# Hybrid FFN and banded-attention kernel: where GpSimd's reciprocal root of the layer norm stands in its step

**Trace summary.** One profiled execution on the slowest core, in us unless ns is written; L12 is line 12 of the kernel. 1 busy time (PEld: TensorE's weight loads), 2 busy tenths in 40 slices (PEclk: granted clock), 3 DMA queues, 4 the chain that ended last, 5 costly groups with the idle time before them and its releaser, 6 DMA issues. The chain is left out here.

```text
span 1602.3 us, 46976 instructions
## 1 busy us (share of the span) xinstructions
PE 1492.1 (93%) x16866; PEld 1142.8 (71%) x16866; DVE 1402.0 (88%) x3859; ACT 1324.3 (83%) x2442; POOL 1141.7 (71%) x911
## 2 busy tenths in 40 slices
PE   5999978899999999999999999999999999779998
PEld 4888745577777677766767777767776777668887
DVE  5999668999999999999999999999998999857885
ACT  5999768888888888888888888888888888749996
POOL 4665367778787887878787878787888777623443
PEclk8999989999999999999999999999999999979999
DMA  5232338899999999999999999999999998962331
GB/s 213 93 123 92 103 68 141 163 175 175 182 176 173 172 171 172 176 180 177 171 174 169 169 183 178 173 178 176 168 166 172 173 164 163 173 148 83 107 108 67
DMA packets 729886, 247.94 MB, mean 155 GB/s; under 512 B 689588, under 2 KB 716472, under 8 KB 729656
## 3 DMA queue, kind: packets, MB, share of 16 engines
q1 hardware_dynamic: 711816, 228.93, 75.8%
q10 hardware_dynamic: 17840, 16.00, 3.7%
HBM read 47.73 MB, written 25.17 MB: 45 GB/s over the span
## 5 line engine op out<-in xcount | busy, mean ns | idle before, releaser
L1302 DVE CUSTOM_DVE_ANT_0 at_prob<-banks,at_masks,pre_s_scale 128x256 f32<-128x256 f32 (+1 forms) x1024 | 421.2, 472 | 27.8 <-PE banks L1733 10.9
L1465 ACT ACTIVATE at_prob<-at_prob,at_top 128x256 f32<-128x256 f32 (+1 forms) x1024 | 428.3, 490 | 15.9 <-DVE at_top L1302 13.4
L1314 DVE TENSOR_TENSOR at_halves<-at_prob,at_halves 128x1024 f16<-128x1024 f32 (+1 forms) x256 | 330.7, 1292 | 3.1 <-ACT at_halves L1474 3.1
L1618 PE MATMUL banks<-at_xt,pre_w_h 128*128 128x512 f16 x1024 | 297.1, 382 | 12.1 <-ACT at_v_l L1493 9.1
L1733 PE MATMUL banks<-at_kt,at_qt 32*128 32x256 f32 (+1 forms) x4096 | 251.1, 381 | 40.9 <-POOL at_qt L1204 20.1
L1733 PEld LDWEIGHTS banks<-at_kt,at_qt 32*128 32x128 f32 x4096 | 197.0, 185 | 102.1 <-issue 97.6
L1474 ACT ACTIVATE at_halves<-at_prob 128x1024 f16<-128x1024 f32 (+1 forms) x256 | 263.3, 1029 | 6.1
L1194 POOL TENSOR_TENSOR at_kt<-at_k_by 128x512 f32<-128x512 f32 x128 | 173.8, 1358 | 65.4 <-DVE at_halves L1314 62.1
L1184 POOL TENSOR_TENSOR at_q_by<-at_q_first,at_tables 128x512 f32<-128x512 f32 x128 | 175.5, 1376 | 61.8 <-DVE at_halves L1314 59.6
L1689 PE MATMUL banks<-at_v_h,at_pt 128*128 128x65 f16 x1984 | 208.0, 195 | 10.1 <-DMA at_pt<-at_halves 7.0
L1689 PEld LDWEIGHTS banks<-at_v_h,at_pt 128*128 128x128 f16 x1984 | 182.0, 98 | 44.7 <-issue 23.0
(11 more groups left out here) (123 smaller groups left out, 3317.5 us busy)
## 6 DMA issues: line engine op xcount, KB each, us to landing
f_x<-in_x SPq DMA_DIRECT2D x16, 512.0 KB, 3.7
x_after_ffn<-f_x SPq DMA_DIRECT2D x16, 512.0 KB, 2.7
f_x<-x_after_attention SPq DMA_DIRECT2D x16, 512.0 KB, 4.3
out_x<-f_x SPq DMA_DIRECT2D x16, 512.0 KB, 3.0
at_x_res<-x_after_ffn ACTq DMA_DIRECT2D x61, 128.0 KB, 2.6
x_after_attention<-at_x_res ACTq DMA_DIRECT2D x58, 128.0 KB, 2.0
at_x_ln<-x_after_ffn SPq DMA_DIRECT2D x32, 128.0 KB, 3.0
at_tables<-in_cos SPq DMA_DIRECT2D x16, 256.0 KB, 3.5
```

What stands on the lines that cost most here:

```text
L1302: last = nc.vector.tensor_tensor_reduce(out=prob[:, n % 2, h, low:2 * P], in0=s_ps[:, h, n % 2 * 2 * P + low:(n % 2 + 1) * 2 * P], in1=mas ...
L1314: nc.vector.tensor_tensor(parts[:, 1, :, :], prob[:, n % 2, :, keys_from(t, b):2 * P], parts[:, 0, :, :], ALU.subtract).then_inc(p_low, 1)
L1465: last = nc.scalar.activation(at, at, ACT.Exp, bias=top[:, n % 2, h:h + 1], scale=-1.0)
L1618: last = nc.tensor.matmul(pr_ps[:, half, :].rearrange("p (b t) -> p b t", b=SB), w[wp][:, k, at:at + P], xt[:, r, :, xp, k, :], start=n == ...
```

**Timings so far.**

| what | before |
|---|---|
| median of 3 runs | 1607.46 us (1604.61 to 1608.63) |
| the profiled execution: time / span | 1604.13 us / 1602.3 us |
| granted TensorE clock, mean | 0.985 |
| PE busy | 1492.1 us (93%) |
| DVE busy | 1402.0 us (88%) |
| ACT busy | 1324.3 us (83%) |
| POOL busy | 1141.7 us (71%) |

**Task.**

```python
def _layernorm(x, eps=1e-05):
    m = mean(x); v = var(x)
    return (x - m) / sqrt(v + eps)

x = x + attn_a(_layernorm(x), W, b)                # one broadcast value row
x = x + ffn(_layernorm(x), W_r, W_k, W_v, mu_r, mu_k)
x = x + attn_b(_layernorm(x), Wq, bq, ...)         # 16 heads of 64, windows of 128, band of 256 keys
x = x + ffn(_layernorm(x), W_r, W_k, W_v, mu_r, mu_k)
```

**Modification.** In POOL's `at_step`, the call of `inverse_std` is moved from behind `x_low_of` at the head of step g = 0 to behind `bias_rows` at the end of step g = 3 just before it. The same superblocks are made, from the same moments, by the same two instructions (an add and a power on 128 x 4 elements).

```diff
             after_p_low(t - 1, 3)
             if t + 7 >= SB:
                 x_low_of(t + 7)
-            if g == 0 and S > -2:
-                inverse_std(S + 2)
             context_low(t - 2)
             key_product(t + 1, 0)
             key_product(t + 1, 3)
...
             query(t + 1, 1)
             query(t + 1, 0)
             bias_rows(t - 4)
+            if g == 3 and S >= -2:
+                inverse_std(S + 3)
```

**Predicted.** PE was taken to set the attention's pace, except where it waits for POOL once a superblock. Winning 1.2 us 14 times gives 17 us, a little taken off for the tight fit: 1592 us, likely between 1584 and 1606.

**Effect.** About level: a run takes 0.15% less time than it did.

| what | before | after |
|---|---|---|
| median of 20 runs each | 1607.32 us (1603.72 to 1610.61) | 1604.93 us (1603.11 to 1608.26) |
| profiled execution: time / span | 1604.13 / 1602.3 us | 1603.84 / 1602.0 us |
| DVE busy | 1402.0 us | 1405.8 us |
| POOL busy | 1141.7 us | 1131.1 us |
| PE's waits for at_qt | 20.1 us, 14 times | 4.8 us, 3 times |

The ratio after to before is 0.9985 (95% interval 0.9979 to 0.9992): 2.4 us faster. The gain is real, but it is a sixth of the 15 us that were forecast, and less than 0.3%. The two profiled executions differ by 0.3 us alone, so their traces show why the 15 us did not come, but not where the 2.4 us did.

The account below looks back on a forecast made before the run.

Parts of the forecast that it names:

- the 15 us that were forecast: Whole kernel: 1592 us predicted, from 17 us of superblock gains with a little taken off because the fit is tight.
- That POOL's late start in step g = 0 costs time: Attention, step g = 0: PE idles 1.55 us for queries POOL finishes late; 14 such waits, 20.1 us in all.
- That a superblock gives 1.2 us, 17 us in all: Step g = 0: PE's 1.55 us wait shrinks to about 0.4 us, winning 1.2 us a superblock, 14 times, 17 us.
- would end near 815.9, just inside that idle time: End of step g = 3: pair starts after normalize at 814.62, needs 1.3 us, fits POOL's idle time from 814.37 to 816.08.
- That if the low half holds the pair back, only 0.3 us a superblock is won, 5 us: End of step g = 3: DVE's low half delays the power, which ends near 817; some 0.3 us a superblock, 5 us.
- That the power might hold the low half back by its 1.02 us: 14 superblocks: low half held 1.02 us, POOL wins 0.3 us; 10 us more, 1617 us; slower by over 0.3%: chance 0.06.

**Why the prediction was wrong.**

The main cause: the moved pair (the add and the power of `inverse_std`) waits for ACT's normalize, which still reads the one buffer of at_rstd, and so it misses by a hair the moment ahead of DVE's low half (the 1.22 us subtraction that makes the low half of a block's probabilities). As the low half runs, the add is held to its end, and the power's 1.02 us stand at the head of the next step as before. With a second buffer each for at_veps and at_rstd, which takes that wait away, the same order of work took 1594.50 us against 1605.74 us of the kernel before in the runs beside it (ratio 0.9927, 0.9913 to 0.9940), where the change as made took 1604.93 us against 1607.32 us (ratio 0.9985, 0.9979 to 0.9992).

- **That POOL's late start in step g = 0 costs time: right.** PE waited 1.55 us for the queries there. With the add and the power left out of all superblocks but the first, the kernel took 1593.50 us, 12.2 us less than the 1605.74 us before (ratio 0.9925, 0.9911 to 0.9938).
- **That a superblock gives 1.2 us, 17 us in all: right in kind, but too large by two fifths (17 us for 12.2).** With the pair out, twelve superblocks took 883.3 us for 894.2, 0.91 us each. Of the 14 waits for at_qt one was not of this kind: 1.78 us at the attention's last score group, where no pair runs, and it stayed with the pair left out (1.80 us). The other 13 sum to 18.3 us, from 0.86 to 1.56 us each; less the 0.4 us of other steps that is an estimate of 13 us, near the 12.2. The 1.2 us was the difference between two neighbouring distances on PE, 19.05 and 17.85 us, and one distance is no mean: in the superblock that it was read from, the four steps on POOL, counted from one x_low (POOL's first operation of a step) to the next, took 18.50, 18.47, 17.84 and 17.96 us before, and 17.87, 18.10, 17.84 and 17.96 us without the pair, 1.0 us less.
- **That the pair "would end near 815.9, just inside that idle time": the step that failed.** It set the start at 814.62, where normalize ends. In the changed kernel the add begins 0.14 us behind normalize's end (814.75 to 814.89), and the low half at 814.91. The add then takes 1.29 us for 0.20, and the power starts at 816.26 where about 814.9 was assumed. POOL's idle time of 1.71 us was there (814.37 to 816.08 before), but for 1.2 us of it DVE's low half was at work (from 814.78), and the add, which began in the same moment as it, was held. What was free to start in was the 0.4 us ahead of it: in the kernel with two buffers the add and the power began there, and the power then ran its 1.02 us beside the low half.
- **That if the low half holds the pair back, only 0.3 us a superblock is won, 5 us: this is what happened, and it was taken as the unlikely case.** The measured 2.4 us is half of it. POOL gained 0.2 us a superblock, and in 10 of 13 the two engines then changed places: POOL's second key product went first, DVE's low half took 2.22 us for 1.21, and PE's wait for the queries (20.1 us before, 4.8 after) was partly replaced by waits for at_v_l (7.9 us before, 14.2 after). That this took back part of the gain is read from the two traces and not shown by a run.
- **That the power might hold the low half back by its 1.02 us and make the kernel slower: it did not.** In the changed kernel the power ran behind the low half in 11 of 13 superblocks, and in the other two it was the power that was held (1.97 and 1.90 us). With two buffers the power started 0.13 us ahead of the low half, and that one took 1.22 us as ever.

That the power's own length is what was lost was shown apart: with a multiplication in its place, the add was still held for 1.29 us, but the second instruction took 0.20 us and the kernel 1595.01 us (ratio 0.9932, 0.9917 to 0.9947). The place behind or ahead of x_low did nothing that could be measured: with the pair ahead of it in step g = 0 the kernel took 1605.37 us (ratio 0.9997, 0.9988 to 1.0006).

The Trainium skill, "SBUF — State Buffer", section "Who interferes with whom", says that a DVE instruction with two SBUF inputs contends with a GpSimd instruction that reads SBUF. The trace agrees: the low half has two such inputs, and the add beside it took 1.29 us for 0.20. The Trainium skill, same page, section "Summary: rules for kernel authors", says of such two operations that the second one to issue fully blocks until the first finishes. Where the low half came first the traces agree: a power begun 0.13 us behind its start took 1.97 us. Where the power came first they do not: with two buffers the low half started 0.13 us into the power's 1.02 us and was not held, and the measurement decides.

What stays open: where in the kernel the 2.4 us were won. The two profiled executions differ by 0.3 us, and twelve superblocks by 0.2 us (894.2 and 894.0), so the traces do not show it.

**What to carry to other kernels.**

An engine's idle time is not worth its whole length to moved work when an operation that it contends with runs in it: when an idle stretch ends with another engine's operation, look at when that one starts, and ask whether the moved work can begin ahead of it (here in 0.4 of 1.7 us). Then ask what the moved work waits for at its new place: a single small buffer that is still being read can decide over the whole gain, and here a second one for two tiles of 16 bytes a partition was worth 0.6% of the kernel (ratio 0.9927 with it, 0.9985 without). When a wait vanishes from the profile and the time stays, look for an operation on another engine that has grown (here DVE's low half, 2.22 us for 1.21).

**What the runs showed of the hardware.**

- With two buffers, the power on POOL (128 x 4 elements) began 0.12 to 0.64 us ahead of DVE's low half in 12 superblocks and ran on beside it. The power took 1.02 us and the low half 1.22 us in each, both as when alone in the kernel before. In the changed kernel the power began 0.13 and 0.20 us behind the low half's start in two superblocks and took 1.97 and 1.90 us. So once begun, most of the power's length ran beside the low half freely; that what contends of it lies at its start is inferred from these two kinds of case.
- The add was held in all 11 superblocks of the changed kernel in which the record has it 0.01 to 0.02 us ahead of the low half (1.28 to 1.29 us), and not in the two where it was 0.09 and 0.15 us ahead (0.20 us). With a multiplication in place of the power there was one case at 0.03 us ahead: the add took 0.20 us and the low half 1.25 us.
- Between the end of ACT's normalize and the start of the add that waited for it lie 0.14 us (814.75 to 814.89) and 0.15 us (962.11 to 962.26).
